# An adaLN block on eight cores: the fourth batch's projections in the first turn, and a reordered FFN part

## The edit

Batch 3's queries and keys are computed before the first turn, in SC2, and its values and gates within it, in SC3, each in place of a `keep_warm`; the queries get a third buffer. VectorE takes two of the four maxima and subtractions of batch 1 in the first turn instead of the second. In the FFN part the residual of batch 3 goes ahead, the gate of batch 3 follows the second FFN product, and VectorE computes the first W1 term of batch 3 in one step, where ScalarE scaled it and GpSimd added it. SyncE waits for the first attention result before the TW2 rows, and for the second before the whole TW2.

```diff
@@ -161,7 +161,7 @@
                     sem(f"{n}_{k}") for n in ("ln_stats", "ln_aggr", "ln_eps", "ln_minus", "ln_power", "ln_ready", "ln_normed"))
         LN1, LN2 = Norm(1), Norm(2)
         hT, hpT = sb("hT", [P, B, S]), sb("hpT", [P, B, NL])
-        QT, K_ch = sb("QT", [P, 2, S]), sb("K_ch", [P, 2, S])
+        QT, K_ch = sb("QT", [P, 3, S]), sb("K_ch", [P, 2, S])
         KM = sb("KM", [P, 2, HG, KW])
         V_c, VBD = sb("V_c", [P, 2, NB, W]), sb("VBD", [P, 3, NB, XD, G])
         tg = sb("tg", [P, B, 2, T * H])
@@ -218,7 +218,7 @@
              "mW2_ready", "ffn1_done", "gelu_done", "ffn2_done", "scaled", "back_done", "o_ready"))
 
 
-        Q_BANK = [SC[0]] + [TB[0]] * (B - 1)
+        K_BANK, Q_BANK, V_BANK = [TB[0]] * 3 + [SC[2]], [SC[0], TB[0], TB[0], SC[2]], [TB[1]] * 3 + [SC[3]]
         XT = [MB[0][:, 0:S]] * 3 + [TB[0][:, 0:S]]
 
 
@@ -254,11 +254,13 @@
                     sp.dma_start(TW1[r, 0, t:t + 2], ins["TW1_rows"][r, t:t + 2]).then_inc(tw_loaded[n], 16)
                 for n in range(2):
                     sp.wait_ge(tw_loaded[n], 16 * (t // 2 + 1))
+            sp.wait_ge(att_ready, 1)
             for t in range(0, BT, 2):
                 for n, r in enumerate(ROWS):
                     sp.dma_start(TW2[r, 0, t:t + 2], ins["TW2_rows"][r, t:t + 2]).then_inc(tw_loaded[n], 16)
                 for n in range(2):
                     sp.wait_ge(tw_loaded[n], 16 * (2 + t // 2 + 1))
+            sp.wait_ge(att_ready, 2)
             for e in range(0, EW, 2):
                 for n, r in enumerate(ROWS):
                     sp.dma_start(TW2_whole[r, e:e + 2], ins["TW2_whole"][r, e:e + 2]).then_inc(whole_2_loaded[n], 16)
@@ -322,7 +324,7 @@
                 for e in experts:
                     n = EW * b + e
                     if b >= EARLY:
-                        pool.wait_ge(W1_terms_ready, n - EW * EARLY + 1)
+                        pool.wait_ge(W1_terms_ready, n - EW * EARLY + 1 - (b == B - 1))
                         pool.wait_ge(W1_added, n)
                         nc.gpsimd.tensor_tensor(W1_part[:, b], W1_part[:, b] if e else N_["W1T"], W1_scaled_act[:, e], ALU.add
                                                 ).then_inc(W1_added, 1)
@@ -363,7 +365,7 @@
                     whole_experts_1(i - (B - 2))
             pool.wait_ge(W2_added, 2 * EW)
             whole_experts_1(2, range(1, EW))
-            whole_experts_1(3)
+            whole_experts_1(3, range(1, EW))
 
         @block.scalar
         def _(act):
@@ -394,10 +396,10 @@
                 if b >= 1:
                     if b >= 3:
                         act.wait_ge(km_ready, b - 1)
-                    nc.scalar.copy(K_ch[:, k], TB[0][:, S:2 * S]).then_inc(k_ready, 1)
-                if b >= 2:
-                    act.wait_ge(s_done[1], b - 1)
-                nc.scalar.copy(QT[:, k], Q_BANK[b][:, 0:S]).then_inc(q_ready, 1)
+                    nc.scalar.copy(K_ch[:, k], K_BANK[b][:, S:2 * S]).then_inc(k_ready, 1)
+                if b >= 3:
+                    act.wait_ge(s_done[1], b - 2)
+                nc.scalar.copy(QT[:, b % 3], Q_BANK[b][:, 0:S]).then_inc(q_ready, 1)
 
             def front_latents(b):
                 act.wait_ge(gqkv_done, b + 1)
@@ -409,8 +411,8 @@
                 act.wait_ge(v_done, b + 1)
                 if b >= 2:
                     act.wait_ge(vbd_ready, b - 1)
-                nc.scalar.copy(V_c[:, k].rearrange("p n x -> p (n x)"), TB[1][:, 0:S]).then_inc(v_ready, 1)
-                nc.scalar.activation(tg[:, b].rearrange("p k n -> p (k n)"), TB[1][:, S:S + T * 2 * H], ACT.Tanh,
+                nc.scalar.copy(V_c[:, k].rearrange("p n x -> p (n x)"), V_BANK[b][:, 0:S]).then_inc(v_ready, 1)
+                nc.scalar.activation(tg[:, b].rearrange("p k n -> p (k n)"), V_BANK[b][:, S:S + T * 2 * H], ACT.Tanh,
                                      scale=0.5).then_inc(tg_ready, 1)
 
             def second_affine(b):
@@ -491,15 +493,16 @@
                                      TB[0][:].rearrange("p (t g s) -> p t g s", t=T, g=LG), ACT.Exp).then_inc(pl_ready, 1)
                 nc.scalar.activation(PL[:, :, S:S + P], TB[1][:, 0:LG * P].rearrange("p (g s) -> p g s", g=LG),
                                      ACT.Exp).then_inc(pl_ready, 1)
-                if 1 <= i < B - 2:
-                    front_queries_keys(i + 2)
-                    front_values(i + 2)
-                    front_latents(i + 2)
+                if i == 1:
+                    front_latents(B - 1)
                 for q in range(G):
                     act.wait_ge(t_done[q], i + 1)
                     if i >= 1:
                         act.wait_ge(pv_done, i)
                     nc.scalar.activation(PT[:, q].rearrange("p k s -> p (k s)"), TB[q % 2][:], ACT.Exp).then_inc(p_ready[q], 1)
+                if i == 0:
+                    front_queries_keys(B - 1)
+                    front_values(B - 1)
                 if i >= 1:
                     normed(LN2, i - 1)
 
@@ -525,7 +528,7 @@
             second_affine(B - 1)
             gate_relu(B - 1)
             gated(1)
-            scaled_experts_1(3, range(EW))
+            scaled_experts_1(3, range(1, EW))
             gelu(2)
             gated(2)
             gelu(3)
@@ -704,7 +707,7 @@
                 nc.vector.scalar_tensor_tensor(gates[:], gates_sign[:], -1.0, size, ALU.add, ALU.mult).then_inc(signed_gates, 1)
 
             for i in range(B):
-                for q in range(4):
+                for q in range(2 if i == 1 else 0, 4):
                     maximum(q, i)
                     lowered(q, i)
                     if i == 0:
@@ -723,6 +726,9 @@
                     latent_low(0)
                     latent_values(2)
                     pooled(3)
+                    for q in range(2):
+                        maximum(q, 1)
+                        lowered(q, 1)
                 if i == B - 1:
                     coefficients(1)
                 if i >= 1:
@@ -771,26 +777,30 @@
             mixed_2(0)
             mixed_biases(1)
             coefficients(2)
-            whole_experts_2(1, (0, 1))
+            whole_experts_2(1, (0,))
             first_residual(B - 1)
             mixed_1(1)
-            whole_experts_2(1, (2,))
+            whole_experts_2(1, (1,))
             normed(LN2, B - 1)
-            whole_experts_2(1, (3,))
+            whole_experts_2(1, (2, 3))
             mixed_2(1)
             second_residual(0)
+            whole_experts_2(2, (0, 1))
             mixed_biases(2)
-            whole_experts_2(2, (0, 1))
-            coefficients(3)
             whole_experts_2(2, (2,))
             mixed_1(2)
+            coefficients(3)
+            dve.wait_ge(W1_added, EW * (B - 1))
+            nc.vector.scalar_tensor_tensor(W1_part[:, B - 1], TW1_whole[:, 0], g_rows[:, B - 1, PASSES:PASSES + 1],
+                                           N_["W1T"], ALU.mult, ALU.add).then_inc(W1_added, 1)
             whole_experts_2(2, (3,))
             mixed_2(2)
             whole_experts_2(3, (0, 1))
             second_residual(1)
-            whole_experts_2(3, (2, 3))
             mixed_biases(3)
+            whole_experts_2(3, (2,))
             mixed_1(3)
+            whole_experts_2(3, (3,))
             mixed_2(3)
             second_residual(2)
             second_residual(B - 1)
@@ -819,8 +829,8 @@
                 elif b == 2:
                     pe.wait_ge(hT_ready, B)
                 else:
-                    pe.wait_ge(pl_ready, 2 * (b - 2) + 1)
-                mm(TB[0][:, S:2 * S], A_["wk"], hT[:, b], start=True, stop=True)
+                    pe.wait_ge(s_low[3], 1)
+                mm(K_BANK[b][:, S:2 * S], A_["wk"], hT[:, b], start=True, stop=True)
                 mm(Q_BANK[b][:, 0:S], A_["wq"], hT[:, b], start=True, stop=True).then_inc(qk_done, 1)
 
             def latent_qkv(b):
@@ -841,22 +851,20 @@
                 last.then_inc(gqkv_done, 1)
 
             def values_gates(b):
-                if b >= 3:
-                    pe.wait_ge(pl_ready, 2 * (b - 2) + 2)
-                elif b == 2:
+                if b == 2:
                     pe.wait_ge(lat_low, 2)
                 elif b == 1:
                     pe.wait_ge(tg_ready, 1)
                 for kb in range(NB):
                     for h in range(HG):
-                        mm(TB[1][W * h:W * h + W, kb * W:(kb + 1) * W], hT[:, b, kb * W:(kb + 1) * W],
+                        mm(V_BANK[b][W * h:W * h + W, kb * W:(kb + 1) * W], hT[:, b, kb * W:(kb + 1) * W],
                            A_["wv"][:, h * W:(h + 1) * W], start=True, stop=True)
                 if b == 0:
                     pe.wait_ge(wg_ready, 1)
                 for t in range(T):
                     for q in range(BT):
                         o = t * P + W * q
-                        last = mm(TB[1][W * q:W * q + W, S:S + T * 2 * H].rearrange("p (k t h) -> p k t h", k=2, t=T)[:, :, t, :],
```

(24 more changed lines are left out.)

## What the kernel has to compute

```python
h = layernorm(x) * (1 + ca) + sa
# local: 16 heads, windows of 32, each sees itself and the window before
local  = softmax(mask(Q K^T / sqrt(8))) V
# remote: 8 heads against 64 pooled latents
remote = softmax(mask(GQ GK^T / sqrt(8))) GV @ r_out_w
x = x + ga * ((sigmoid(gate_l(Q)) * local + sigmoid(gate_r(Q)) * remote) @ w_out)
h = layernorm(x) * (1 + cb) + sb
g = mean_over_positions(relu(h @ gate_w1.T + gate_b1) @ gate_w2.T + gate_b2)   # 8 experts
mW1, mb1 = W1 + sum_e g[e] TW1[e], b1 + sum_e g[e] Tb1[e]
mW2, mb2 = W2 + sum_e g[e] TW2[e], b2 + sum_e g[e] Tb2[e]
x = x + gb * (gelu(h @ mW1.T + mb1) @ mW2.T + mb2)
```

## The kernel as it stood

| what | value |
|---|---|
| time, 3 runs | median 116.55 us, 115.7 to 118.56 |
| the profiled execution | 116.75 us; span on its slowest core 114.8 us |
| spans of the other seven cores | 112.1 to 113.3 us |
| granted TensorE clock | 0.984 on the profiled core, 0.999 to 1.000 on the others |
| busy share of the span | TensorE 91%, VectorE 68%, GpSimd 51%, ScalarE 43% |
| chain of waits, by engine | TensorE 61%, VectorE 20%, issue 8%, ScalarE 4%, GpSimd 4% |

### Profiler output for the unedited kernel

How to read it: one execution, slowest core, us unless ns; L and a number is a source line. 1 busy time by engine, 2 the same in 40 slices (tenths; PEclk the granted TensorE clock), 3 DMA queues, 4 the chain that set the end, 5 groups by cost and what they waited for, 6 DMA issues and landing times.

```text
span 114.8 us, 4341 instructions; the slowest of 8 cores (112.1 to 114.8 us)
## 1 busy us (share of the span) xinstructions
PE 104.6 (91%) x1847; PEld 67.9 (59%) x1847; DVE 78.5 (68%) x184; ACT 49.6 (43%) x116; POOL 58.8 (51%) x79
## 2 busy tenths in 40 slices
PE   5999999999899896998999989999899999999870
PEld 2466664656766683767576575778535564565550
DVE  0657996810196992077996969989997994996501
ACT  0426448534600462601364314637355645393150
POOL 2405689996000079200003999459997359488000
PEclk9999999999999999589999999999999999999999
DMA  3993614424316244250000000000000001001011
GB/s 77 185 273 114 179 36 158 138 61 177 110 73 176 40 164 120 71 168 20 0 6 0 6 0 6 0 6 6 0 0 0 3 0 51 0 0 46 4 42 46
DMA packets 3663, 7.35 MB, mean 64 GB/s; under 512 B 573, under 2 KB 2237, under 8 KB 3645
## 3 DMA queue, kind: packets, MB, share of 16 engines
q1 hardware_dynamic: 3069, 6.72, 19.8%
q10 hardware_dynamic: 576, 0.37, 1.4%
HBM read 6.56 MB, written 0.52 MB: 62 GB/s over the span
## 4 chain that ended last, share of the span: by engine, by line
PE 61%; DVE 20%; issue 8%; ACT 4%; POOL 4%; POOLq 1%; DVEq 0%; ACTq 0%
PE SC L1041 7%; PE TB L950 6%; PE TB L996 6%; DVE W_part L646 6%; PE SC L933 5%; PE MB L967 4%; POOL W_part L327 4%; PE TB L1132 3%; PE SC L1117 3%; DVE lrec L733 3%; DVE mx L589 2%; PE TB L823 2%; PE TB L852 2%; PE SC L925 2%; PE MB L977 2%
## 5 line engine op out<-in xcount | busy, mean ns | idle before, releaser
L283 POOL TENSOR_TENSOR ve<-mv,eps_row 128x2 f32<-128x2 f32 x8 | 1.6, 195 | 28.6 <-DVE mv L553 28.6
L733 DVE RECIPROCAL lrec<-MB 128x128 f32<-128x128 f32 x4 | 3.8, 958 | 14.4 <-PE MB L967 14.4
L303 POOL TENSOR_TENSOR KM<-K_ch,const_in 128x1024 f32<-128x1024 f32 x3 | 5.7, 1894 | 13.0 <-ACT K_ch L397 13.0
L502 ACT ACTIVATE PT<-TB 128x512 f32<-128x512 f32 x16 | 9.0, 596 | 7.4 <-PE TB L950 7.4
L596 DVE TENSOR_TENSOR SL<-SC,mx 128x512 f32<-128x512 f32 x16 | 11.1, 692 | 0.6
L589 DVE TENSOR_REDUCE mx<-SC 128x8 f32<-128x512 f32 x16 | 10.9, 680 | 0.6 <-PE SC L933 0.6
L950 PE MATMUL TB<-const_in,SL 128*128 128x128 f32 x64 | 9.5, 288 | 0.8 <-ACT PT L502 0.3
L1041 PE MATMUL SC<-warm 128*128 128x512 bf16 x26 | 8.8, 474 | 1.2 <-DVE warm L660 1.2
L996 PE MATMUL TB<-VBD,PT 128*32 128x36 f32 x480 | 9.6, 247 | 0.0
L996 PEld LDWEIGHTS TB<-VBD,PT 128*32 128x32 f32 x480 | 9.1, 124 | 0.8 <-issue 0.4
L327 POOL TENSOR_TENSOR W_part<-W_part,W_scaled_act 128x512 f32<-128x512 f32 x6 | 8.4, 1400 | 1.8 <-DVE W_part L646 1.1
(11 more groups left out here) (160 smaller groups left out, 227.8 us busy)
## 6 DMA issues: line engine op xcount, KB each, us to landing
TW_whole<-in_TW_whole SPq DMA_DIRECT2D x4, 352.0 KB
TW<-in_TW_rows SPq DMA_DIRECT2D x4, 352.0 KB
TW_whole<-in_TW_whole SPq DMA_DIRECT2D x4, 160.0 KB
TW<-in_TW_rows SPq DMA_DIRECT2D x4, 160.0 KB
x_all<-in_x_rows SPq DMA_DIRECT2D x4, 128.0 KB, 5.7
out_rows<-x_all SPq DMA_DIRECT2D x4, 128.0 KB, 1.7
ffn_in<-in_ffn_pack SPq DMA_DIRECT2D x1, 416.6 KB
attn_in<-in_attn_pack SPq DMA_DIRECT2D x1, 257.0 KB, 5.2
```

The source lines that it names most:

```text
L502: nc.scalar.activation(PT[:, q].rearrange("p k s -> p (k s)"), TB[q % 2][:], ACT.Exp).then_inc(p_ready[q], 1)
```

## Timing with the edit

The kernel now needs 4.2% less time.

The changed kernel takes 111.7 us (median of 4 runs, 111.4 to 111.94); beside it the kernel before took 116.97 us (4 runs, 115.7 to 118.56). The ratio is 0.958, with a 95% interval of 0.949 to 0.968: faster. The profiled execution took 111.94 us, the span of its slowest core 110.2 us, of the other seven 109.1 to 109.8 us.

What follows compares the result with a forecast made beforehand. TensorE, busy 91%, was taken to bound the attention turns, and GpSimd's fourth-batch sum the end. Turns gain some 1.4 us, the end 1.4, the residual perhaps 0.3: about 3 us off, giving 113.2 us, range 111.6 to 115.2.

Steps and rivals of the forecast that it cites:

- The three terms of the sum: Second turn 1.9 us shorter, first turn about 0.5 us longer, end of the FFN part 1.4 us sooner, perhaps 0.3 more.
- 1.9 us of projections leave the line: Second turn: batch 3's queries, keys, values and gates leave TensorE's queue between projection and score transposes, saving 1.9 us.
- the moved maxima: Second turn: two maxima with subtractions, 2.7 us of VectorE, move into 7.8 us of idleness, so transposes find data ready.
- 0.5 us more, for projections in place of padding: First turn: queries and keys, 1.1 us, replace 0.75 us of filler; values and gates, 0.83 us, replace 0.65 us.
- 1.4 to 1.7 us, with the fourth batch's first W1 term on VectorE and three adds left to GpSimd: FFN end: GpSimd's last sum ends about 105.0 instead of 106.43 us, 1.4 us sooner; the reordered residual may add 0.3.
- No gain counted from the moved weight loads: SyncE's later loads of TW2 weights: the forecast counted no gain from them.
- the profiled core's 2 us of half clock: The profiled core lost some 2 us in a half-clock stretch that the other cores lack.
- The feared other side: Lost filler or later weight loads bring lower clock or a late instruction into every run: 2 to 4 us back, about 117.

## Review

### Why the prediction was right, and where it was off

The forecast was 113.2 us, from 111.6 to 115.2: 3.3 us less. Measured were 111.7 us, inside the range by 0.1 us. Direction and mechanism held; the gain was larger, because one loss was left standing that the change removed, and no term of the sum stood for it. The three terms of the sum were each off by 0.1 to 0.4 us, and partly for other reasons than forecast.

**Main cause, as shown.** On every core the changed kernel needs 3.0 us less from the first latent scores to the end, 89.55 us against 92.55 us on an undisturbed core. The second turn is 1.97 us shorter, the first 0.21 us longer, and the FFN part 1.26 us shorter (with the old FFN order put back, it took 23.05 us again instead of 21.79, and the kernel 113.4 us). The rest comes from the slowest core, which sets the time. In the order of before, TensorE stands in the first two turns, as I read it, for instructions that land late, on five of eight cores of the profiled run, for 0.4 to 1.1 us each, and core 5 then ran at half clock, which together cost it 3.2 us. In the new order none of 32 profiled cores does so in these turns, over the changed kernel and three variants of it, whether or not SyncE waits for the first two attention results before the later weight loads. How the rest of the 4.9 to 5.3 us between the medians divides among such waits, falls of the clock and chance wasn't measured.

**Second turn: 1.9 us of projections leave the line.** Right in size, 1.97 us, but with the wrong consumer. The forecast held that the transposes of the scores would have waited for VectorE's maxima. With the maxima put back in the second turn the transposes of the scores still found their data ready; it was the latent values' sum that waited, 0.75 us, for the pooled values that VectorE makes after the maxima and the residual. The turn then took 15.03 us instead of 14.1: the projections alone are worth 1.04 us, the maxima, moved besides, the other 0.93. The forecast named the moved maxima as the condition of the 1.9 us, but gave them no price.

**First turn: 0.5 us more, for projections in place of padding.** Mis-sized; 0.21 us. The queries and keys cost their 0.31 us over the filler, but the latent transposes behind them took 0.12 us less. The values and gates were to cost 0.18 us over their filler and cost 0.04: before, TensorE stood 0.13 us behind that filler until ScalarE's exponentials were done, and now the values cover that.

**FFN part: 1.4 to 1.7 us, with the fourth batch's first W1 term on VectorE and three adds left to GpSimd.** Mis-sized, 1.26 us. GpSimd's last adds fell from 5.81 us (four) to 4.62 us (three), and the third batch's adds began 0.26 us sooner after the last turn and took 0.24 us less. But GpSimd's idle time between the two batches grew from 1.87 to 2.32 us: its third batch ended at 94.88 us, VectorE, in the middle of a W2 step, mixed at 95.35 us, and the coefficients and the first term follow only then. That gives 1.19 + 0.26 + 0.24 - 0.45 = 1.24 us.

**No gain counted from the moved weight loads.** Right for the edit itself: in the kernel before, these two waits of SyncE alone gave a ratio of 1.001 (0.996 to 1.007), and taken out of the changed kernel they left every stage from the first latent scores on as it was.

**The step that failed: the profiled core's 2 us of half clock were set aside as a thing of that core, and so stayed in the forecast time.** The fall came right behind a wait that has its place in the program: TensorE stood still in the middle of eight matmuls, 1.07 us, until 1.27 us after a 16 KB block of instructions had landed, and four more cores stood at the same places. Such waits are in the 116.55 us that the sum started from. An estimate from an undisturbed core instead (first scores at some 20 us, 92.55 us behind them, 1.9 us around the span: 114.5 us), less 3.0 us, gives 111.5 us. That the wait brought the fall is argued, not shown: falls to half clock also came at 14 us, ahead of the first turn, on one core of the changed kernel without SyncE's waits and on two of the kernel before with its later weight loads held back, with no late block ahead of them.

What the late blocks hang on is shown in part. With no weight loads in the second turn, the old order has none there (16.00 to 16.11 us on all cores), and they come up in the third turn, where the loads then run, on four cores; with the moved projections there are none in the second turn either, loads or not. So at that place it took both, the loads and an order whose small matmuls use up the blocks there. Shifting the blocks by 160 instructions, with nearly the same work, moved the waits to other lines and cost more, 123.2 us beside 118.2 us. That the moved values, about 80 matmuls with their weight loads, give the next block the time it needs is my reading of this, not measured by itself; nor was the place in the first turn tested without the loads.

**The feared other side**, a fall of the clock from the lost fillers or the later loads, did not show: the granted clock in the changed kernel's four runs was 0.994 to 1.000 on every core.

### What to carry to other kernels

When one core of eight is slower and its clock fell, look for what TensorE did just before the fall, and on the other cores too. An idle stretch put down to "issue" inside a group of like matmuls can hang on the program: here a change of order removed it, and a shift of the instructions brought it up elsewhere. The forecast should start from an undisturbed core, with that loss as a term of its own.

When work leaves one engine's line, look for the work of the other engines that then holds it up, and move that too: here half of the second turn's gain came from two maxima and their subtractions on VectorE.

### What the runs showed of the hardware

An instruction block that lands late holds TensorE, as far as the traces show it: in the kernel before it went on 1.23 to 1.57 us after the landing of a 16 KB transfer, in all seven waits seen, and with the blocks shifted 1.1 to 1.5 us after. Such a transfer took 0.9 to 2.3 us in the kernel before. The profile puts a wait of this kind at a group's first matmul down to whichever result came last, in the kernel before to VectorE's attention result, 0.5 us earlier; the group's weight loads tell the two apart, since the first of them had already started at 37.18 us and the second came at 37.63 us.

TensorE was busy 0.93 us of the 2 us from 43 to 45 us on core 5 of the kernel before and all of the next; then the core was granted half clock (1.2 instead of 2.4 GHz, 0.50 in the rows) from 46.3 to 49.7 us. Its second turn took 18.76 us, against 17.20 us on core 7, whose wait at that place was 0.80 instead of 1.07 us and whose clock stayed up.
